# Mixing product and output projection placed earlier in TensorE's half batch, and x2, a and their statistics taken by VectorE directly behind the subtraction

## Chip, core, metric

One core of a Trainium2 chip runs one program. The metric is device time in microseconds for one execution, the median of several. All data is float32 in HBM at the start and at the end; the input is 32 batches of 256 tokens of 128 numbers.

## What is computed

A transformer layer with latent attention, two layer norms inside the feed-forward part, and a mixture of experts. Cut to what matters:

```python
def _L0_attn_ref(x, ...):                 # per batch: T=256, 8 heads, 2 groups, latent 32
    q, k, v = ...                         # k and v through a 32-wide latent
    scores = q . k * scale, causal
    probs = softmax(scores)
    return (probs @ v) @ wo

def _L0_ffn_ref(x, ...):
    n = layer_norm(x, g1, be1)
    x = x + n + (n @ mix_w + mix_b)
    res = x
    n = layer_norm(x, g2, be2)
    topw, topi = top_k(softmax(n @ router_w), 2)
    y = sum over the 2 chosen experts of topw * (silu(n @ w1[e] + b1[e]) @ w2[e] + b2[e])
    return res + y

x = layernorm(x + _L0_attn_ref(x, ...))
x = layernorm(x + _L0_ffn_ref(x, ...))
```

## The kernel before, in words

The kernel has three stages: attention with the router (to about 550 us), the experts over blocks of 256 gathered rows, and a last norm. The change touches the first stage only.

This stage is a software pipeline over the 32 batches. Every engine has a function `step(b)`, and `in_fours` runs it from b = -2 to b = 39: the first and the last steps written out, steps 12 to 27 in a counted loop of four steps a turn. Each engine has one queue in program order; all ordering between engines is by semaphores written by hand. In one step the engines work on several batches: scores and softmax of b and b+1, the sums of b-1, the output projection of b-2, the norm and the mixing product of b-3, the router of b-4. The routing of a pair of batches (thirty small VectorE operations, list `ROUTE`) is spread over two steps: pieces 0, 1 and 2 to 16 in an even step, 17 and 18 to 29 in an odd one.

The scores of one group of four heads fill four PSUM banks (`X`), and there is only one such set. So a step has two halves, one per group: TensorE writes the scores, VectorE takes the maxima (L1045, L1046), VectorE and ScalarE subtract them into SBUF (L1055, L1057, L909), TensorE transposes the differences (L670), ScalarE takes the exponentials (L899), TensorE multiplies by the values (L685) and by ones (L689).

The other four banks are a ring. `RING` (L311) names, in the order of TensorE's program, which product lies in which: entry i lies in bank i mod 4, and `ring_free` lets TensorE write an entry when the readers of the entry four places before are done. `readers` (L314) names them: for m1 that VectorE has taken x2 (`b_dve`), for wvo that it has taken a (`a_dve`), and in even steps also that the ranks are copied (`r_dve`, piece 17, at the head of VectorE's next step); for pv and k, v, q, xt, x2t, ct a copy of ScalarE; for v also the logits on VectorE.

The softmax sums go a long way: ScalarE copies them with the values product (L925), SyncE writes them to memory and reads them back in another layout (L376, L378), VectorE takes reciprocals (L1064), SyncE writes these (L381) and then broadcasts them with four transfers into `rec_bc` (L386), and VectorE multiplies by them in the next step (`latents`, ylT, L1070). Behind the broadcasts in SyncE's queue stand the loads of xr (L391) and xq (L372) and the next sums.

GpSimd takes from VectorE the statistics of a and of x2 (L1091) and makes cen (L529), r2 and its companions (L534 to L541), rs1 (L548), x12 (L551), x1 (L556) and x1c (L559); the indirect transfers of the routed rows (L513) stand between these. x2 needs x1c. In the order of its queue, VectorE's step before the change is:

```python
                maxes(b.shift(1), 0)
                subtract(b.shift(1), 0)
                reciprocals(b.shift(-1))
                router(b.shift(-4), b)
                second_norm(b.shift(-3), b)
                first_norm(b.shift(-2), b)
```

Ahead of these stand, in the same step, routing pieces 0, 1 or 17, `maxes(b, 1)`, `subtract(b, 1)`, `latents(b - 2)` and the routing pieces 2 to 16 or 18 to 29. `router` makes the logits (L1080) and waits for ScalarE's copy of v; `second_norm` takes x2 (L1102) and its statistics, `first_norm` a (L1111) and its statistics (`stats`, L1088 and L1091).

Of the kernel before, what the change touches and what calls it, by code (L numbers as in the profile page):

```python
# [10 lines left out]
ALU = mybir.AluOpType  # L11
# [3 lines left out]
P = 128  # L15
# [65 lines left out]
def build(nc, x, wq, wk_down, wv_down, wk_up, wv_up, wo, g1, be1, mix_w, mix_b, g2, be2, router_w, w1, b1, w2, b2, out):  # L81
# [3 lines left out]
    QT = T // P  # L85
# [18 lines left out]
    with ExitStack() as ctx:  # L104
# [81 lines left out]
        ve1 = sb("ve1", [P, 2, QT], part=attention)  # L186
        rs1 = sb("rs1", [P, 2, QT], part=attention)
        ve2 = sb("ve2", [P, QT], part=attention)
        r2 = sb("r2", [P, QT], part=attention)
        mr2 = sb("mr2", [P, QT], part=attention)  # L190
        nb2 = sb("nb2", [P, QT], part=attention)
        x1 = sb("x1", [P, QT, D], part=attention)
# [115 lines left out]
        CONSTS = 28  # L308
        LAG = dict(before=2, after=8, first=3)

        RING = ("f0 f1 k pv f2 q x2t ct", "f0 f1 pv f2 v m1 xt wvo")  # L311
        RING = [(name, half) for half in range(2) for name in RING[half].split()]

        def readers(name, half, b):  # L314
# [134 lines left out]
        def _(pool):  # L449
# [68 lines left out]
            def step(b):  # L518
                even = b.parity == 0
                q = b.pair_shift(-4)  # L520
                if even:
                    fetch(q)
                c, old = b.shift(-3), b.shift(-4)
                if c.exists():

                    wait(pool, a_dve, c.n(A_DVE, 5))
                    wait(pool, ct_done, c.n(1))
                    wait(pool, a_pool, c.n(A_POOL))
                    pool.tensor_tensor(cen[:], a_sb[:], mv1[:, :, 0].unsqueeze(2).broadcast_to([P, QT, D]),  # L529
                                       ALU.subtract).then_inc(a_pool, 1)  # L530
                if old.exists():

                    wait(pool, b_dve, old.n(B_DVE, 6))
                    pool.tensor_scalar(ve2[:], mv2[:, :, 1], EPS, None, ALU.add, ALU.bypass).then_inc(b_pool, 1)  # L534
                    wait(pool, b_pool, old.n(B_POOL, 1))
                    wait(pool, z2_done, old.n(1))
                    pool.tensor_tensor(r2[:], ve2[:], half_neg[:, 0:QT], ALU.pow).then_inc(b_pool, 1)
                    wait(pool, b_pool, old.n(B_POOL, 2))
                    pool.tensor_tensor(mr2[:], mv2[:, :, 0], r2[:], ALU.mult).then_inc(b_pool, 1)
                    wait(pool, b_pool, old.n(B_POOL, 3))  # L540
                    pool.tensor_scalar(nb2[:], mr2[:], -1.0, None, ALU.mult, ALU.bypass).then_inc(b_pool, 1)  # L541
                enqueue(q, range(0, 2) if even else range(5, 6))
                if c.exists():
                    pool.tensor_scalar(ve1[:, 0], mv1[:, :, 1], EPS, None, ALU.add, ALU.bypass).then_inc(a_pool, 1)
                    pool.tensor_scalar(ve1[:, 1], mv1[:, :, 1], 1.0 + EPS, EPS * EPS, ALU.mult, ALU.add
                                       ).then_inc(a_pool, 1)
                    wait(pool, a_pool, c.n(A_POOL, 3))
                    pool.tensor_tensor(rs1[:].rearrange("p k t -> p (k t)"), ve1[:].rearrange("p k t -> p (k t)"),  # L548
                                       half_neg[:, 0:2 * QT], ALU.pow).then_inc(a_pool, 1)
                if old.exists():  # L550
                    pool.tensor_tensor(x12[:, bass.ds(old.n(QT), QT), :], x1[:], x2[:], ALU.add).then_inc(b_pool, 1)  # L551
                if c.exists():
                    wait(pool, a_pool, c.n(A_POOL, 4))
                    if old.exists():
                        wait(pool, b_pool, old.n(B_POOL, 5))
                    pool.tensor_tensor(x1[:], cen[:], rs1[:, 0].unsqueeze(2).broadcast_to([P, QT, D]),  # L556
                                       ALU.mult).then_inc(a_pool, 1)
                    wait(pool, a_pool, c.n(A_POOL, 5))
                    pool.tensor_tensor(x1c[:], x1[:], c1[:].unsqueeze(1).broadcast_to([P, QT, D]),  # L559
                                       ALU.add).then_inc(a_pool, 1)  # L560
                enqueue(q, range(2, 5) if even else range(6, 8))
# [35 lines left out]
        def _(pe):  # L597
# [203 lines left out]
            def step(b):  # L801
                scores(b, 1)
                fill(b, 0, 0)
                fill(b, 0, 1)
                keys(b.shift(1), b)
                values(b.shift(-1), 1, b)
                fill(b, 0, 2)
                queries(b.shift(1), b)
                x2_to_columns(b.shift(-4), b)
                centred_to_columns(b.shift(-3), b)  # L810

                scores(b.shift(1), 0)
                fill(b, 1, 0)
                fill(b, 1, 1)
                values(b, 0, b)
                fill(b, 1, 2)
                values_and_logits(b.shift(1), b.shift(-4), b)
                mixed(b.shift(-3), b)
                x_to_columns(b.shift(2), b)
                project_out(b.shift(-2), b.pair_shift(-3) if b.parity == 0 else None, b)  # L820
                if isinstance(b.group, int) and NB <= b.off < NB + EXPERTS * FT // 8:
                    fold_b1(b.off - NB)

# [58 lines left out]
        def _(act):  # L882
# [44 lines left out]
            def step(b):  # L927
                c, p = b.shift(1), b.shift(1).parity
                exps(b, 0, 0)
                exps(b, 0, 1)  # L930
                move(c, k_read, b, "k", 0, k_sb[:, p].rearrange("p g t -> p (g t)"), k_done, s_done, c.n(8, -8))
                subtract(b, 1)
                q = b.pair_shift(-3)
                if q.exists() and b.parity == 0:
                    wait(act, r_dve, q.n(R_DVE, 2))
                    nc.scalar.activation(expd[:], shifted[:], ACT.Exp).then_inc(r_act, 1)
                keep_values(b.shift(-1), 1, b)
                exps(b, 0, 2)
                move(c, q_read, b, "q", 0, q_sb[:, p].rearrange("p g t -> p (g t)"), q_done, s_done, c.n(8, -8))
                d = b.shift(-4)  # L940
                move(d, x2t_read, b, "x2t", 0, x2T[:], x2t_done, lg_done, d.n(1))
                d = b.shift(-3)
                move(d, ct_read, b, "ct", 0, cenT[:], ct_done, m1_done, d.n(1))
                d = b.shift(-4)
                if d.exists():
                    wait(act, b_pool, d.n(B_POOL, 4))
                    for t in range(QT):
                        ins = nc.scalar.activation(rows_all[:, bass.ds(d.n(QT, t), 1), 0:D], x2[:, t:t + 1], ACT.Identity,
                                                   bias=nb2[:, t:t + 1], scale=r2[:, t:t + 1])
                    ins.then_inc(z2_done, 1)  # L950

                exps(b, 1, 0)
                exps(b, 1, 1)
                subtract(b.shift(1), 0)
                keep_values(b, 0, b)
                exps(b, 1, 2)
                move(c, v_read, b, "v", 1, v_sb[:, p].rearrange("p t g l -> p (t g l)"), v_done, pv_done, c.n(8, -8))
                d = b.shift(2)
                move(d, xt_read, b, "xt", 1, xT[:], xt_done, v_done, d.n(1))
# [45 lines left out]
        def _(dve):  # L1005
# [66 lines left out]
            def router(c, b):  # L1072
                if c.exists():
                    if b.shift(1).exists():
                        wait(dve, v_read, b.shift(1).n(1, 1))
                    wait(dve, lg_done, c.n(1, 1))
                    wait(dve, b_pool, c.n(B_POOL, 2))
                    for t in range(QT):
                        at = 2 * GROUPS * LAT + t * EXPERTS
                        ins = v.scalar_tensor_tensor(logits[:, c.parity, t], ring("v", 1, b)[:, at:at + EXPERTS],  # L1080
                                                     r2[:, t:t + 1], rb[:], ALU.mult, ALU.add)
                    ins.then_inc(lg_read, 1)

            def stats(src, st, mv, done, value):
# [8 lines left out]
            def second_norm(c, b):  # L1093
                if c.exists():
# [6 lines left out]
                    for t in range(QT):  # L1101
                        v.scalar_tensor_tensor(x2[:, t], o[:, t * P:(t + 1) * P], rs1[:, 1, t:t + 1], x1c[:, t],  # L1102
                                               ALU.mult, ALU.add).then_inc(b_dve, 1)
                    stats(x2, st2, mv2, b_dve, lambda k: c.n(B_DVE, 2 + k))

            def first_norm(c, b):
                if c.exists():
# [2 lines left out]
                    wait(dve, a_pool, c.n(A_POOL, 3 - A_POOL))  # L1110
                    v.tensor_tensor(a_sb[:], ring("wvo", 1, b)[:, 0:T].rearrange("p (t d) -> p t d", t=QT),  # L1111
                                    xr[:, c.parity], ALU.add).then_inc(a_dve, 1)
                    stats(a_sb, st1, mv1, a_dve, lambda k: c.n(A_DVE, 1 + k))

            down8 = iota_down[:].unsqueeze(1).broadcast_to(small)
# [68 lines left out]
            def step(b):  # L1184
# [13 lines left out]

                maxes(b.shift(1), 0)
                subtract(b.shift(1), 0)  # L1200
                reciprocals(b.shift(-1))
                router(b.shift(-4), b)
                second_norm(b.shift(-3), b)
                first_norm(b.shift(-2), b)

            in_fours(dve, NB, step, **LAG)

# [130 lines left out]
```

## Time and profile before

| | |
|---|---|
| median of 3 runs | 914.0 us (912.45 to 915.15) |
| the profiled execution | 914.19 us, its span 912.4 us |
| mean granted TensorE clock | 0.908 |
| busy, share of the span | TensorE 78%, VectorE 68%, ScalarE 57%, GpSimd 55% |
| chain that ended last | TensorE 39%, VectorE 20%, issue 17%, ScalarE 9%, GpSimd 7%, DMA 4% |

In the rows below, PE is TensorE, PEld its weight load, DVE VectorE, ACT ScalarE, POOL GpSimd and SPq SyncE's DMA queue. Times are microseconds from the start of the span; L with a number is a line of the kernel. Shares are averages over three stages with different limits, so what the attention stage does is read from its own windows and its timeline. Within it, the reduces L1045 are a good ruler: there are two per step.

### The profile page before, as it was taken

The numbers are of one execution on the slowest core, as the hardware profiler recorded it, in microseconds if no ns is written. First come the engines' busy times: TensorE is split into PE (matmuls) and PEld (weight loads), VectorE is DVE, ScalarE is ACT, GpSimd is POOL, SyncE is SP. The second block draws the span as 40 slices with busy tenths as digits, with TensorE's granted clock in tenths as the row PEclk, the third lists the DMA queues.
The fourth block names the chain that finished last, engine by engine and source line by source line (L and its number), as shares of the span: only waits on it lengthen the run. The fifth ranks groups of instructions, "written<-read, shape, count | busy, mean of one in ns | idle before, by whom it ended". The sixth has DMA issues, their size and how long they took to land.

```text
span 912.4 us, 28775 instructions
## 1 busy us (share of the span) xinstructions
PE 713.6 (78%) x8257; PEld 620.2 (68%) x8258; DVE 621.8 (68%) x2211; ACT 519.1 (57%) x1295; POOL 498.2 (55%) x728
## 2 busy tenths in 40 slices
PE   5886999998989898989897650699999999992000
PEld 4665777776767676767676540699999999992000
DVE  2443688888787878788887457376776777674564
ACT  1474667666665666666665121566666666761433
POOL 2001435676666665666667777255555555555453
PEclk9999999999999999999999755799999999997555
DMA  4017111222121211212111103222222222222554
GB/s 122 19 27 232 50 38 45 68 57 62 48 63 49 59 54 51 56 55 56 54 56 49 45 24 95 61 77 76 68 79 73 79 69 71 71 75 75 172 174 138
DMA packets 95484, 65.99 MB, mean 72 GB/s; under 512 B 19779, under 2 KB 84906, under 8 KB 95417
## 3 DMA queue, kind: packets, MB, share of 16 engines
q1 hardware_dynamic: 86712, 48.09, 19.7%
q0 software_dynamic: 8704, 17.06, 5.7%
q8 instruction: 35, 0.57, 0.3%
q14 instruction: 33, 0.26, 0.1%
HBM read 41.18 MB, written 24.97 MB: 72 GB/s over the span
## 4 chain that ended last, share of the span: by engine, by line
PE 39%; DVE 20%; issue 17%; ACT 9%; POOL 7%; DMA 4%; SPq 2%; DVEq 1%; POOLq 0%; ACTq 0%
PE bank L863 13%; PE scores L851 4%; PE scores L852 4%; PE scores L853 4%; DVE negm L1046 3%; PE bank L670 3%; ACT diff L909 3%; POOL queue_scratch L513 2%; DVE st L1088 2%; DMA yv<-y_scratch 2%; PE scores L645 2%; PE bank L839 2%; PE bank L685 2%; ACT ys L925 2%; DVE x L1102 1%
## 5 line engine op out<-in xcount | busy, mean ns | idle before, releaser
L572 POOL DMA_INDIRECT y_scratch<-yb,dest x144 | 140.4, 975 | 121.6 <-DVE gate_b L1267 96.2
L899 ACT ACTIVATE probsT<-bank 128x512 f32<-128x512 f32 x192 | 110.7, 609 | 116.0 <-PE bank L670 116.0
L979 ACT ACTIVATE hT<-scores,b_cur 128x256 f32<-128x256 f32 x288 | 113.2, 475 | 76.8 <-PE scores L853 75.7
L863 PE MATMUL bank<-w_sb,hT 128*128 x1152 | 140.2, 275 | 0.0
L863 PEld LDWEIGHTS bank<-w_sb,hT 128*128 128x128 f32 x1152 | 134.2, 192 | 0.0
L670 PE MATMUL bank<-ident,diff 128*128 128x128 f32 x768 | 115.9, 289 | 7.5 <-DVE x L1102 7.4
L909 ACT ACTIVATE diff<-scores,negm 128x256 f32<-128x256 f32 (+1 forms) x256 | 86.8, 423 | 41.9 <-DVE negm L1046 41.9
L529 POOL TENSOR_TENSOR cen<-a_sb,mv 128x256 f32<-128x256 f32 x32 | 19.6, 612 | 160.8 <-DVE mv L1091 160.8
L1045 DVE TENSOR_REDUCE negm<-scores 128x4 f32<-128x1024 f32 x64 | 78.0, 1219 | 37.4 <-PE scores L655 36.8
L670 PEld LDWEIGHTS bank<-ident,diff 128*128 128x128 f32 x768 | 84.9, 145 | 24.1 <-issue 12.7
L851 PE MATMUL scores<-zT_hi,w_cur 128*128 128x256 f32 x288 | 87.7, 304 | 0.2
L852 PE MATMUL scores<-zT_lo,w_cur 128*128 128x256 f32 x288 | 81.9, 284 | 0.0
L853 PE MATMUL scores<-zT_hi,w_cur 128*128 128x256 f32 x288 | 81.4, 283 | 0.0
L513 POOL DMA_INDIRECT queue_scratch<-stage,slots x64 | 66.3, 1036 | 20.5 <-issue 20.5
L513 POOL DMA_INDIRECT queue_scratch<-rows_all,slots x64 | 65.5, 1024 | 20.4 <-issue 19.9
L645 PE MATMUL scores<-k_sb,q_sb 32*128 32x256 f32 x512 | 47.1, 436 | 33.3 <-ACT q_sb L919 31.2
L685 PE MATMUL bank<-probsT,v_sb 128*32 128x256 f32 (+1 forms) x1024 | 68.2, 339 | 2.3 <-DVE a_sb L1111 1.8
L1273 DVE CAST w_cur<-w_sb 128x512 fp32r x72 | 32.9, 457 | 51.3 <-ACT hT L979 32.5
L689 PE MATMUL bank<-probsT,ones_col 128*32 128x256 f32 (+1 forms) x1024 | 66.0, 330 | 0.0
L998 ACT ACTIVATE o_sb<-acc,nb,r 128x128 f32<-128x128 f32 x64 | 26.3, 482 | 58.1 <-POOL nb L591 58.1
L851 PEld LDWEIGHTS scores<-zT_hi,w_cur 128*128 128x128 f32 x288 | 55.4, 192 | 0.9 <-issue 0.6
L852 PEld LDWEIGHTS scores<-zT_lo,w_cur 128*128 128x128 f32 x288 | 55.7, 193 | 0.0
(197 smaller groups left out, 1723.9 us busy)
## 6 DMA issues: line engine op xcount, KB each, us to landing
xb<-queue_scratch SPq DMA_DIRECT2D x72, 132.0 KB, 2.2
rec_bc<-recips_scratch SPq DMA_DIRECT2D x128, 64.0 KB
yv<-y_scratch SPq DMA_DIRECT2D x32, 256.0 KB, 3.2
xq<-in_L_attn_x SPq DMA_DIRECT2D x32, 128.0 KB, 2.3
xr<-in_L_attn_x SPq DMA_DIRECT2D x32, 128.0 KB, 2.3
out<-o_sb SPq DMA_DIRECT2D x16, 256.0 KB, 2.2
y_scratch<-yb,dest POOLq DMA_INDIRECT x144
queue_scratch<-pad_rows SPq DMA_DIRECT2D x16, 132.0 KB, 2.7
```

Source lines behind the costliest of these rows:

```text
L513: pool.indirect_dma_start(out=queue_d, out_offset=bass.IndirectOffsetOnAxis(ap=slots[:, q.parity, k, t:t + 1], axis=0), in_=row, in_offset ...
L572: pool.indirect_dma_start(out=y_d, out_offset=bass.IndirectOffsetOnAxis(ap=dest[:, p, m:m + 1], axis=0), in_=yb[:, p, m, :], in_offset=Non ...
L670: ins = tr(o[:, r * P:(r + 1) * P], diff[:, g, r, at:at + P], ident[:])
L685: mm(o[LAT * r:LAT * (r + 1), at:T], v_sb[:, p, n, g, :], pt, start=first, stop=not first, skip_group_check=True)
L851: mm(o, hi, zT_hi[:, p], start=True, stop=False)
L852: mm(o, hi, zT_lo[:, p], start=False, stop=False)
L853: ins = mm(o, lo, zT_hi[:, p], start=False, stop=True)
L863: ins = mm(bank[4 + p][:, m * P:(m + 1) * P], hT[:, p, f, m * P:(m + 1) * P], w2_sb[:, bass.ds(e, 1), f, :].rearrange("p e d -> p (e d)"), ...
L899: nc.scalar.activation(probsT[:, g, f].rearrange("p r k -> p (r k)"), ring(f"f{f}", g, c)[:], ACT.Exp).then_inc(exp_done, 1)
L909: ins = nc.scalar.activation(diff[:, g, r, at:at + n], X[:, r, at:at + n], ACT.Identity, bias=negm[:, g, t, r:r + 1])
L979: nc.scalar.activation(hT[:, p, f, :], bank[2 * p + f // 2][:, (f % 2) * BLOCK:(f % 2 + 1) * BLOCK], ACT.Silu, bias=b1_cur[:, p, f:f + 1]) ...
L1045: v.tensor_reduce(negm[:, g, 1], X[:, :, 0:T], axis=AX.X, op=ALU.max, negate=True)
```

## The change

TensorE's step does the mixing product and the output projection (with the rank products of an even step) ahead of the second values product, and the ring's second half is reordered to match: four places behind x2t and ct there are now m1 and wvo, behind m1 comes v, and behind wvo comes xt (before, they were pv, f2, xt and wvo in these two banks). VectorE's step takes x2 and a right after the second subtraction, then the statistics of both (`both_stats`), then the reciprocals and the logits. r2 gets two halves by parity, since the logits now read it after GpSimd may write the next one. Every function called is one that the kernel had, or is in the diff.

```diff
-        r2 = sb("r2", [P, QT], part=attention)
+        r2 = sb("r2", [P, 2, QT], part=attention)
...
-        RING = ("f0 f1 k pv f2 q x2t ct", "f0 f1 pv f2 v m1 xt wvo")
+        RING = ("f0 f1 k pv f2 q x2t ct", "f0 f1 m1 wvo pv f2 v xt")
...
-                    pool.tensor_tensor(r2[:], ve2[:], half_neg[:, 0:QT], ALU.pow).then_inc(b_pool, 1)
+                    pool.tensor_tensor(r2[:, old.parity], ve2[:], half_neg[:, 0:QT], ALU.pow).then_inc(b_pool, 1)
                     wait(pool, b_pool, old.n(B_POOL, 2))
-                    pool.tensor_tensor(mr2[:], mv2[:, :, 0], r2[:], ALU.mult).then_inc(b_pool, 1)
+                    pool.tensor_tensor(mr2[:], mv2[:, :, 0], r2[:, old.parity], ALU.mult).then_inc(b_pool, 1)
...
                 fill(b, 1, 0)
                 fill(b, 1, 1)
+                mixed(b.shift(-3), b)
+                project_out(b.shift(-2), b.pair_shift(-3) if b.parity == 0 else None, b)
                 values(b, 0, b)
                 fill(b, 1, 2)
                 values_and_logits(b.shift(1), b.shift(-4), b)
-                mixed(b.shift(-3), b)
                 x_to_columns(b.shift(2), b)
-                project_out(b.shift(-2), b.pair_shift(-3) if b.parity == 0 else None, b)
...
-                    stats(x2, st2, mv2, b_dve, lambda k: c.n(B_DVE, 2 + k))
...
+
+            def both_stats(c, old):
+                if old.exists():
+                    stats(x2, st2, mv2, b_dve, lambda k: old.n(B_DVE, 2 + k))
+                if c.exists():
                     stats(a_sb, st1, mv1, a_dve, lambda k: c.n(A_DVE, 1 + k))
...
                 maxes(b.shift(1), 0)
                 subtract(b.shift(1), 0)
+                second_norm(b.shift(-3), b)
+                first_norm(b.shift(-2), b)
+                both_stats(b.shift(-2), b.shift(-3))
                 reciprocals(b.shift(-1))
                 router(b.shift(-4), b)
-                second_norm(b.shift(-3), b)
-                first_norm(b.shift(-2), b)
```

The two other readers of r2 (ScalarE's z2, L948, and the logits, L1080) take the half of their batch's parity.

## Rows read from the trace of the kernel before

**Rows 1.** Stage table: window, length, busy time per engine, clock, DMA share, GB/s
```profile
core 0: us, PE busy (x) PEld busy (x) DVE busy (x) ACT busy (x) POOL busy (x), PEclk, DMA share, GB/s
99.85:206.55 106.70, 99.24 (x1418) 80.77 (x1416) 86.53 (x271) 73.09 (x183) 59.08 (x96) 1.00 0.19 52
206.55:448.06 241.51, 216.40 (x2994) 171.07 (x2992) 195.81 (x608) 156.46 (x393) 159.22 (x248) 0.99 0.19 54
448.06:490.58 42.52, 38.64 (x558) 30.84 (x556) 35.39 (x117) 28.83 (x74) 30.41 (x46) 1.00 0.20 55
```

**Rows 2.** VectorE's waits in the counted loop: total us, times, longest
```profile
DVE logits L1080 <- ACT v_sb L919: 22.9, 16, 2.4
```

**Rows 3.** VectorE's timeline, unrolled steps: start us, us, line, operation, idle before
```profile
167.06 0.68 DVE L1070 TENSOR_TENSOR ylT<-rec_bc,ys 128x512 f32<-128x512 f32 x1
...
170.57 1.22 DVE L1045 TENSOR_REDUCE negm<-scores 128x4 f32<-128x1024 f32 x1 [0.20 <-PE scores L655]
...
173.37 0.24 DVE L1064 RECIPROCAL recips<-sums 128x16 f32<-128x16 f32 x1
174.95 0.36 DVE L1080 SCALAR_TENSOR_TENSOR logits<-bank,r,rb 128x8 f32<-128x8 f32 x2 [1.34 <-ACT v_sb L919]
175.22 0.60 DVE L1102 SCALAR_TENSOR_TENSOR x<-bank,rs,x1c 128x128 f32<-128x128 f32 x2
...
177.74 0.25 DVE L1091 BATCH_NORM_AGGREGATE mv<-st 128x2 f32<-128x6 f32 x2
...
178.21 1.22 DVE L1045 TENSOR_REDUCE negm<-scores 128x4 f32<-128x1024 f32 x1
...
181.00 0.68 DVE L1070 TENSOR_TENSOR ylT<-rec_bc,ys 128x512 f32<-128x512 f32 x1
...
184.87 1.22 DVE L1045 TENSOR_REDUCE negm<-scores 128x4 f32<-128x1024 f32 x1
```

**Rows 4.** VectorE's timeline, counted loop: the last of the twelve pieces
```profile
258.46 0.76 DVE L1162 COPY rows_all<-top_w 128x8 f32 x1
```

**Rows 5.** VectorE and SyncE's queue: the round trip of the reciprocals
```profile
497.82 0.25 DVE L1064 RECIPROCAL recips<-sums 128x16 f32<-128x16 f32 x1 [1.15 <-DMA sums<-sums_scratch]
...
503.31 0.69 DVE L1070 TENSOR_TENSOR ylT<-rec_bc,ys 128x512 f32<-128x512 f32 x1 [0.55 <-DMA rec_bc<-recips_scratch]
...
161.48 3.23 SPq L386 DMA_DIRECT2D rec_bc<-recips_scratch  x4
...
175.28 1.71 SPq L386 DMA_DIRECT2D rec_bc<-recips_scratch  x4
```

**Rows 6.** TensorE's timeline: scores and the x transposes
```profile
169.37 0.71 PE L645 MATMUL scores<-k_sb,q_sb 32*128 32x256 f32 x8 [0.93 <-ACT q_sb L919]
...
188.71 0.38 PE L701 MATMUL bank<-ident,xq 128*128 128x128 f32 x2
```

**Rows 7.** GpSimd's timeline: cen and the 256-wide operations behind it
```profile
178.37 0.61 POOL L529 TENSOR_TENSOR cen<-a_sb,mv 128x256 f32<-128x256 f32 x1 [2.56 <-DVE mv L1091]
...
185.74 0.73 POOL L551 TENSOR_TENSOR x<-x 128x256 f32<-128x256 f32 x1
...
187.44 0.73 POOL L559 TENSOR_TENSOR x1c<-x,c 128x256 f32<-128x256 f32 x1 [0.18 <-POOL x L556]
...
192.66 0.61 POOL L529 TENSOR_TENSOR cen<-a_sb,mv 128x256 f32<-128x256 f32 x1 [0.68 <-DVE mv L1091]
...
198.90 0.72 POOL L551 TENSOR_TENSOR x<-x 128x256 f32<-128x256 f32 x1
```

**Rows 8.** GpSimd and VectorE side by side in an early even step
```profile
126.09 0.76 POOL L551 TENSOR_TENSOR x<-x 128x256 f32<-128x256 f32 x1
...
126.30 0.60 DVE L1139 SCALAR_TENSOR_TENSOR gate<-first_hot,gate 128x32 f32<-128x32 f32 x1
...
127.16 0.53 DVE L1141 TENSOR_TENSOR equal<-gate,top_w 128x32 f32<-128x32 f32 x1
...
128.17 0.42 DVE L1144 TENSOR_TENSOR second_hot<-iota_down,rank 128x32 f32<-128x32 f32 x1
```

**Rows 9.** VectorE's timeline in the drain: x2 of batch 28
```profile
499.67 0.61 DVE L1102 SCALAR_TENSOR_TENSOR x<-bank,rs,x1c 128x128 f32<-128x128 f32 x2 [1.00 <-PE bank L776]
```

More of the change, by code:

```diff
@@ L948, in step @@
                         ins = nc.scalar.activation(rows_all[:, bass.ds(d.n(QT, t), 1), 0:D], x2[:, t:t + 1], ACT.Identity,
-                                                   bias=nb2[:, t:t + 1], scale=r2[:, t:t + 1])
+                                                   bias=nb2[:, t:t + 1], scale=r2[:, d.parity, t:t + 1])
                     ins.then_inc(z2_done, 1)
@@ L1080, in router @@
                         ins = v.scalar_tensor_tensor(logits[:, c.parity, t], ring("v", 1, b)[:, at:at + EXPERTS],
-                                                     r2[:, t:t + 1], rb[:], ALU.mult, ALU.add)
+                                                     r2[:, c.parity, t:t + 1], rb[:], ALU.mult, ALU.add)
                     ins.then_inc(lg_read, 1)
```

## The prediction

> **What bounds the kernel now.** I read the stage table first, then the waits of VectorE (DVE) and its timeline over one even and one odd step, then SyncE's queue, TensorE and GpSimd (POOL) beside it. The edited loops fill the attention stage. The windows of [rows 1] run from a score reduce (L1045) to a score reduce: 7.5 steps before the counted loop (106.70 us, 14.23 a step), 16 in it (241.51, 15.09 a step), 3 behind it (42.52, 14.17). The clock there is 0.99 to 1.00, so no reserve lies in it. No engine is full: VectorE is busy 195.81 of 241.51 us, TensorE 216.40 with overlapping matmuls. Most of VectorE's idle is one wait: 22.9 us in 16 steps, 1.43 a step, at the logits for ScalarE's copy of v [rows 2]. In that time x2, a and the statistics could be taken, and they are in VectorE's queue behind it. This is the gain that the diff can bring.
>
> I call M0 the start of the reduce L1045 for group 0 and M1 that for group 1; M1 is the first of the two in the code's step, but I count a step from M0 to M0. On VectorE [rows 3]: M0 at 170.57, the reciprocal 2.80 later, x2 at 175.22, the last aggregate ends at 177.99, M1 at 178.21, ylT at 181.00 (2.79 behind M1), fifteen routing pieces, M0 again at 184.87.
>
> **The change part by part.**
> Removed: no arithmetic. r2 in two halves costs nothing: same instructions, 128x2 each.
>
> VectorE. x2, both a and the statistics now stand between the subtraction and the reciprocal. From x2's start to the last aggregate's end they took 177.99 - 175.22 = 2.77 us [rows 3]; interleaved I take 2.7. Logits then find v_sb already copied, and the idle 1.3 to 1.4 us is gone from the way to M1: M0 to M1 becomes 7.64 - 1.34 = 6.3 here [rows 3].
>
> But the reciprocal itself moves back: its end was at M0 + 2.80 + 0.24 = 3.04 and is now at M0 + 2.80 + 2.7 + 0.24 = 5.75. Behind it hangs a round trip through memory: SyncE writes the reciprocals, waits, issues four broadcasts (1.71 us, [rows 5]), and VectorE's ylT in the next step waits for all. Where nothing hid it, ylT began at 503.31, after a reciprocal that ended at 497.82 + 0.25 = 498.07: 5.24 us [rows 5]. Before the change ylT came 181.00 - 173.61 = 7.39 us behind the reciprocal [rows 3], so the trip had 2.15 us to spare. The shift of 2.7 is more than that, and the shorter way to M1 takes cover away too: ylT could start at M0 + 6.3 + 2.8 = 9.1 and its data come at M0 + 5.75 + 5.25 = 11.0. ylT stalls for about 1.9 us, and the routing pieces and M0 are queued behind it. The broadcasts' issue varies: 1.71 us mostly, once 3.23 [rows 5]; for the trip I take 5.25, with 5.0 and 5.6 as ends.
>
> So a step has a new closed loop: M0, subtraction, norms, reciprocal, trip, ylT, routing, M0. The two parities differ only in the last term: ylT to M0 takes 184.87 - 181.00 = 3.87 with the fifteen pieces, 170.57 - 167.06 = 3.51 with the twelve [rows 3]. Unrolled: 5.75 + 5.25 + 3.69 = 14.69, against 14.2 now. Steps of the counted loop are 0.9 longer now; 0.3 of that is one copy of the twelve pieces that takes 0.76 us there [rows 4] and 0.17 unrolled, in about every other step. Of the other 0.6, waits written into the loop's code, most lie between M0 and M1, which the trip now covers, and I take 0.15 (an estimate) into the closed loop: 14.84 against 15.09.
>
> Neighbours. POOL's chain hangs on the last aggregate: cen starts about 0.4 behind it, and its three 256-wide tensor operations L551, L556, L559 start 185.74 - 178.37 = 7.37 us after cen in one parity and 198.90 - 192.66 = 6.24 in the other, and end 187.44 + 0.73 - 185.74 = 2.43 later [rows 7]. The aggregate is at M0 + 5.5, so these three run from M0 + 13.3 or 12.1 on. The routing pieces follow ylT, at M0 + 11.65, for 3 us. They meet in every step, and both are tied to the same aggregate, so jitter does not part them. What a meeting costs is in [rows 8]: with L551 at 126.09 and its two followers, VectorE's small operations with two SBUF inputs took 0.60, 0.53 and 0.42 in place of 0.19, together 0.98 us. Before the change the full triple shows in this one step; else one stretched piece in half of the steps. I add 1.0 per step, bounds 0.5 (some pieces are reduces, which show no stretch) and 1.5. The old stretched copy is not counted again: it is one of these.
> The Trainium skill has a rule that speaks against this change (SBUF — State Buffer, "SBUF: two separate sides"): the port pair that VectorE and GpSimd share is locked by whichever starts first for its whole instruction, also against a VectorE operation with two SBUF inputs. By that rule at its worst the three would hold VectorE for nearly all of their 2.4 us in each step, 1.4 more than I take, which would give 938 + 26 x 1.4 = 974 us. The stretched pieces agree with it in kind, and 0.98 is their measured price.
>
> TensorE. m1 (4 matmuls), wvo (8) and, in even steps, the two rank matmuls go ahead of the values product. wvo needs ylT and ranks need both_hot, ready by about M0: no new wait of weight. The ring turns: logits/v now wait until x2 is read out of the bank (VectorE at M0 + 3.5; TensorE gets there at about M0 + 4.3 or later): nothing. The x transposes now take wvo's bank, and in an even step that bank is only free after the rank copy, which stands at the head of VectorE's next step, behind reciprocal and logits: about M0 + 6.3. Today TensorE is at these transposes (0.38 us) at 188.71, 3.84 behind M0 at 184.87. It will be at the scores behind them at about M0 + 6.9; the reduce follows a score product by 170.57 - 169.37 = 1.20 [rows 3, 6], so M1 is at 8.1 and ylT due at 10.9. The trip gives 11.0. So this new wait takes away all that the even step could gain, but costs nothing on top of the loop.
> x2 needs POOL's x1c, written by L559, which ends at M0 + 15.7 at the latest, when x2 is due at the next M0 + 2.8, 18.5: no wait. SyncE: behind the later broadcasts stand xr, xq and the next sums transfers; after a trip's broadcasts, issued by M0 + 5.75 + (175.28 + 1.71 - 173.61) = 9.1, these two cost some 0.9 (an estimate from the 0.4 of one broadcast) and end at M0 + 10.0; ScalarE writes the next sums behind its own part of the next subtraction, not before M1 + 2.8: just enough.
>
> Outside the steps. At the end x2 no longer waits behind the reciprocal, whose sums come late, and the logits; it began at 499.67, and then for m1 [rows 9]. About 1.5 us gained, kept through the drain, where the chain over POOL rules. At the start norms no longer stand behind the one reciprocal that waits for the weight transfers, and the early reciprocals come later: 0 taken, 3 either way.
>
> Sum: 26 steps. 10 unrolled x (14.69 + 1.0 - 14.2) = 14.9; 16 in the loop x (14.84 + 1.0 - 15.09) = 12.0; drain -1.5; the first two of these steps have no routing: -1. Together +24. The profiled run's own time is 914.19 (span 912.4 and 1.8 around it); the median is 914.0. Predicted: 938 us.
>
> **The rivals.**
> 1. Loop and port meetings as above: 938, by its bounds 26 x (-0.25 - 0.5) = -20 and 26 x (0.35 + 0.2) = +14: 918 to 952. Chance 0.66.
> 2. The loop binds but POOL's operations slip past the routing pieces (0 to 0.3 a step). For it: until now they mostly missed. Against it: both hang on the same aggregate. 914 + 4.9 - 4.0 - 2.5 = 912 without any, 920 with 0.3. Chance 0.17.
> 3. The other side, faster: the trip is hidden anyway. It decides at a trip of 9.1 - 5.75 = 3.4 us: then ylT runs about when it is due and only the even step's x transposes are late. Odd-to-even halves gain 1.2 us, 13 times: -16, so 898. Against it: 5.24 us where it was seen uncovered, and four issues alone take 1.71. Chance 0.08.
> 4. Worse: broadcasts stretched as in the 3.23 us issue in every step (+1.5 x 26), or x2 late for x1c because the meetings stretch POOL too: 955 to 975. Chance 0.09.
>
> **How the numbers follow.** The likeliest is 938. The range 915 to 952 takes in case 1 but for its edges and most of case 2. A measurement of this kernel tells about 0.3% from no change, 2.7 us. Faster: case 3 and a quarter of case 2, 0.12. Within 0.3%: 0.07, all of case 2. Slower: 0.81.
>
> **What would show it.** In the profile after: the wait of ylT (L1070's successor) for the broadcasts in nearly every step, 1 to 2 us; reciprocal end to ylT 5.0 to 5.6; no idle at the logits; small routing pieces of 0.4 to 0.75 us under L551 to L559's successors; in even steps TensorE waiting at the x transposes for the rank copy; steps of 15.6 to 15.9 in the counted loop. Wrong, if ylT shows no wait, or if the steps come out below 15.

## The result, and the profile after

| | before | after |
|---|---|---|
| median | 914.58 us (912.45 to 915.67) | 940.94 us (940.27 to 941.58) |
| ratio, 95% interval | | 1.0291 (1.0270 to 1.0313) |
| profiled execution, its span | 914.19, 912.4 | 940.27, 938.5 |
| mean granted TensorE clock | 0.908 | 0.886 |

The kernel became 26.4 us slower. The page's summary of the chain that ended last shows the kind of it: DMA had 4% of the span and SyncE's queue (SPq) 2%, and now the three steps of the reciprocals' trip stand among its largest entries.

```profile
PE 40%; DVE 22%; issue 14%; DMA 11%; SPq 5%; POOL 4%; ACT 3%; DVEq 1%; POOLq 0%; ACTq 0%
PE bank L863 14%; DMA rec_bc<-recips_scratch 4%; PE scores L851 4%; PE scores L852 4%; PE scores L853 4%; DMA recips_scratch<-recips 3%; PE bank L670 3%; SPq L386 3%; DVE st L1088 2%; PE scores L645 2%; DVE negm L1046 2%; DMA yv<-y_scratch 2%; POOL queue_scratch L513 2%; PE bank L839 2%; PE bank L711 2%
```

The stage table of after, between the same score reduces as [rows 1] (TensorE's busy time first, the granted clock third from the end):

```profile
97.11:215.41 118.30, 104.03 (x1409) 84.81 (x1410) 90.56 (x271) 73.92 (x181) 57.89 (x96) 0.94 0.16 44
215.41:470.04 254.63, 220.65 (x2994) 177.15 (x2992) 202.49 (x608) 158.96 (x392) 160.67 (x247) 0.95 0.19 52
470.04:517.31 47.27, 40.75 (x562) 32.98 (x561) 38.04 (x116) 29.52 (x73) 29.83 (x46) 0.96 0.17 50
```

Against [rows 1] that is +11.6 us in 7.5 unrolled steps, +13.1 in the 16 of the counted loop and +4.75 in the last 3; the first window starts 2.7 earlier. Together 26.7; behind the steps about 0.6 comes back. The clock is the second thing to see: 0.94 to 0.96 where it was 0.99 to 1.00.

The waits of VectorE and TensorE in the counted loop of after (total us, times, longest). The wait at the logits [rows 2] has no row any more; four others stand in its place, and in the kernel before none of the four has a row there:

```profile
DVE negm L1045 <- PE scores L655: 21.0, 12, 2.7
DVE ylT L1070 <- DMA rec_bc<-recips_scratch: 10.3, 8, 1.8
...
PE bank L701 <- DVE ranks L1150: 13.3, 8, 1.9
...
PE bank L749 <- DVE both_hot L1149: 6.6, 8, 1.5
```

VectorE's timeline of after over one step and its ends, with two of GpSimd's three 256-wide operations:

```profile
285.43 0.69 DVE L1070 TENSOR_TENSOR ylT<-rec_bc,ys 128x512 f32<-128x512 f32 x1 [1.14 <-DMA rec_bc<-recips_scratch]
...
289.69 1.23 DVE L1045 TENSOR_REDUCE negm<-scores 128x4 f32<-128x1024 f32 x1
...
294.83 0.25 DVE L1091 BATCH_NORM_AGGREGATE mv<-st 128x2 f32<-128x6 f32 x2 [0.15 <-DVE st L1088]
295.06 0.25 DVE L1064 RECIPROCAL recips<-sums 128x16 f32<-128x16 f32 x1
295.33 0.36 DVE L1080 SCALAR_TENSOR_TENSOR logits<-bank,r,rb 128x8 f32<-128x8 f32 x2
295.66 0.22 DVE L1150 COPY ranks<-bank 128x64 f32<-128x64 f32 x1
297.60 1.23 DVE L1045 TENSOR_REDUCE negm<-scores 128x4 f32<-128x1024 f32 x1 [1.71 <-PE scores L655]
...
300.72 0.69 DVE L1070 TENSOR_TENSOR ylT<-rec_bc,ys 128x512 f32<-128x512 f32 x1
...
301.67 0.71 POOL L551 TENSOR_TENSOR x<-x 128x256 f32 x1
301.75 0.72 DVE L1154 TENSOR_TENSOR_SCAN totals<-keep,counts 128x32 f32<-128x32 f32 x1
...
303.37 0.73 POOL L559 TENSOR_TENSOR x1c<-x,c 128x256 f32<-128x256 f32 x1 [0.18 <-POOL x L556]
303.49 0.67 DVE L1160 TENSOR_TENSOR picked<-first_hot,place 128x32 f32<-128x32 f32 x1
...
305.67 1.23 DVE L1045 TENSOR_REDUCE negm<-scores 128x4 f32<-128x1024 f32 x1
```

Read it against [rows 3]. The last aggregate ends at M0 + 5.4, the reciprocal at M0 + 5.62 (295.06 + 0.25 - 289.69), logits follow without idle. Then VectorE stands still for 1.71 us, until TensorE has written scores that it began late, behind the rank copy: M1 is at M0 + 7.91. ylT begins 5.41 behind the reciprocal's end, with its data just there; in the half before, at 285.43, it waited 1.14. Of the routing pieces, those that fall under a GpSimd operation end within 0.1 us of its end (302.47 beside 302.38, 304.16 beside 304.10).

The chain of waits through the same step, in order of time (start, us, what), closes the loop that the prediction speaks of:

```profile
295.06 0.26 DVE recips L1064
295.43 1.41 DMA recips_scratch<-recips
297.20 0.32 SPq L386
...
298.50 2.20 DMA rec_bc<-recips_scratch
```

But not every step's chain goes that way. The 16 steps of the counted loop, M0 to M0, fall in two kinds: eight take 15.03 to 15.20 us, and eight take 15.98 to 17.84. In the five longest of these (16.77, 16.61, 17.68, 16.70, 17.84) the granted clock fell. Around one of them, windows (us, busy time of TensorE, weight loads, VectorE, ScalarE, GpSimd, clock, DMA share, GB/s) and TensorE with VectorE's reduce:

```profile
386.80:390.20 3.40, 2.75 (x36) 2.15 (x37) 0.65 (x5) 0.37 (x1) 1.99 (x5) 0.52 0.13 36
390.20:393.60 3.40, 3.40 (x16) 2.57 (x18) 3.28 (x6) 1.19 (x2) 3.04 (x5) 0.50 0.46 140
393.60:397.00 3.40, 3.38 (x44) 2.34 (x43) 3.00 (x11) 3.24 (x8) 2.87 (x4) 0.98 0.00 0
```

```profile
297.38 1.09 PE L670 MATMUL bank<-ident,diff 128*128 128x128 f32 x8
...
387.45 0.68 PE L701 MATMUL bank<-ident,xq 128*128 128x128 f32 x2 [1.58 <-DVE ranks L1150]
389.87 1.97 PE L670 MATMUL bank<-ident,diff 128*128 128x128 f32 x8
390.06 1.23 DVE L1045 TENSOR_REDUCE negm<-scores 128x4 f32<-128x1024 f32 x1 [2.74 <-PE scores L655]
...
398.90 1.22 DVE L1045 TENSOR_REDUCE negm<-scores 128x4 f32<-128x1024 f32 x1 [1.07 <-PE scores L655]
```

TensorE idled 1.58 us for the rank copy (up to 387.45), and the clock of this window and the next is 0.52 and 0.50, the lower of its two levels (1.2 in place of 2.4 GHz): eight transposes (L670) took 1.97 us, at full clock 1.09, and the next reduce waited 2.74 us for its scores. ylT then found its data there (392.94, no wait), and M0 at 398.90 waited 1.07 us more for TensorE: this step is set by TensorE's row of products behind the rank copy, not by the round trip. Between M0 of batch 5 and M1 of batch 31 two such stretches begin in the kernel before, nine in the kernel after (one more already runs at M0 of batch 5).

### The profile page after: what moved, and what is told of

Its sections match the earlier page's. It is cut to its first block, busy times and chain, and to the rows that moved or that the text cites. A ratio compares the mean times of both kernels' runs of the same rounds, so it can differ in the third digit from the quotient of the medians.

```text
span 938.5 us, 28747 instructions
## 1 busy us (share of the span) xinstructions
PE 723.1 (77%) x8257; PEld 631.9 (67%) x8258; DVE 636.5 (68%) x2211; ACT 523.2 (56%) x1295; POOL 496.3 (53%) x728
## 4 chain that ended last, share of the span: by engine, by line
PE 40%; DVE 22%; issue 14%; DMA 11%; SPq 5%; POOL 4%; ACT 3%; DVEq 1%; POOLq 0%; ACTq 0%
PE bank L863 14%; DMA rec_bc<-recips_scratch 4%; PE scores L851 4%; PE scores L852 4%; PE scores L853 4%; DMA recips_scratch<-recips 3%; PE bank L670 3%; SPq L386 3%; DVE st L1088 2%; PE scores L645 2%; DVE negm L1046 2%; DMA yv<-y_scratch 2%; POOL queue_scratch L513 2%; PE bank L839 2%; PE bank L711 2%
## 5 line engine op out<-in xcount | busy, mean ns | idle before, releaser
L670 PE MATMUL bank<-ident,diff 128*128 128x128 f32 x768 | 119.9, 296 | 0.1
L670 PEld LDWEIGHTS bank<-ident,diff 128*128 128x128 f32 x768 | 88.6, 149 | 16.6 <-issue 12.7
L645 PE MATMUL scores<-k_sb,q_sb 32*128 32x256 f32 x512 | 49.6, 457 | 27.5 <-ACT q_sb L919 24.8
```

Source lines behind the costliest of these rows:

```text
L645: mm(X[:, r, 0:T], q_sb[lat, p, g, P:T], k_sb[lat, p, g, :], start=True, stop=False, skip_group_check=True)
L670: ins = tr(o[:, r * P:(r + 1) * P], diff[:, g, r, at:at + P], ident[:])
```

## The experiments

Unless said otherwise an edit is made to the kernel after; a ratio is to the kernel before, measured beside it on the same chip. There it took 914.3 us beside a to d, 913.5 beside e to h and 911.7 beside i to k, so that differences of medians between these groups can be off by 1 to 3 us; the ratios are not. All kernels compute the whole result; two (e and f) have a transfer more.

| kernel | median us | ratio (95%) | us per step, counted loop |
|---|---|---|---|
| before | 914.58 | | 15.09 |
| after | 940.94 | 1.0291 (1.0270 to 1.0313) | 15.91 |
| a_recip_first | 909.07 | 0.9945 (0.9928 to 0.9963) | 14.86 |
| b_ranks_early | 935.92 | 1.0244 (1.0223 to 1.0265) | 15.70 |
| c_both | 898.49 | 0.9821 (0.9804 to 0.9839) | 14.51 |
| d_pool_later | 936.94 | 1.0255 (1.0232 to 1.0278) | 15.72 |
| e_trip_after | 975.32 | 1.0698 (1.0656 to 1.0741) | 17.12 |
| f_trip_before | 922.55 | 1.0107 (1.0076 to 1.0137) | 15.15 |
| g_recip_first_ranks_behind_a | 879.08 | 0.9627 (0.9598 to 0.9657) | 13.53 |
| h_trip_alone | 918.65 | 1.0083 (1.0049 to 1.0117) | 15.04 |
| i_all | 905.86 | 0.9920 (0.9897 to 0.9943) | 14.61 |
| j_ranks_behind_a_alone | 933.50 | 1.0227 (1.0207 to 1.0246) | 15.73 |
| k_vector_alone | 993.61 | 1.0891 (1.0867 to 1.0915) | 17.80 |

**Is the round trip on the path? A second transfer in it, after and before.** The reciprocals are written twice, one behind the other, ahead of the broadcasts; e does this to the kernel after, f the same to the kernel before.

```diff
+                    sp.dma_start(again_d.rearrange("r g t -> (r g t)").rearrange("(p s) -> p s", p=P), recips[:]
+                                 ).then_inc(S["again"], 16)
+                    wait_apart(sp, S["again"], c.n(16, 16), S["apart_sp"])
...
-                    wait(dve, rec_out, c.n(16))
+                    wait(dve, S["again"], c.n(16))
```

> The changed kernel with one more transfer in series in the round trip: SyncE writes the reciprocals a second time to another place and waits for that before it broadcasts. That adds about 1.65 us to the trip and nothing else on any engine. Closed-loop theory: the trip is on the path of every step, so 26 steps and more become longer by 1.65 each, less what the rank wait of the even steps now hides nothing of: plus 40 to 50 us, 980 to 990. Rival (rank wait and clock set the time, trip hidden): within 5 us of 941.

> The same extra transfer in series in the kernel before. There the trip had about 2.2 us to spare (unrolled steps 7.4 us for 5.2), so the 1.65 us are hidden but for a few steps in which the broadcasts run late: 914 to 919 us. If it were on the path there too, it would be 955.

SyncE's queue and VectorE in e (the added lines shift the numbers: L382 is the old L381, L390 the old L386, and VectorE's are four higher):

```profile
306.36 0.25 DVE L1068 RECIPROCAL recips<-sums 128x16 f32<-128x16 f32 x1
306.71 0.34 SPq L382 DMA_DIRECT2D recips_scratch<-recips  x1
308.20 0.32 SPq L385 DMA_DIRECT2D again_scratch<-recips  x1
309.82 1.71 SPq L390 DMA_DIRECT2D rec_bc<-recips_scratch  x4
...
313.60 0.69 DVE L1074 TENSOR_TENSOR ylT<-rec_bc,ys 128x512 f32<-128x512 f32 x1 [0.29 <-DMA rec_bc<-recips_scratch]
```

A row of the waits in f's counted loop, from 220 to 440 us:

```profile
DVE logits L1084 <- ACT v_sb L923: 19.7, 14, 2.5
```

In the counted loop of e the extra transfer lengthened the trip by about 1.45 us, to 6.4 to 6.6 in most steps (6.99 in the one shown). The kernel after lost 34 us by it (37 by the ratios, 1.070 against 1.029), its counted loop 1.21 a step. That is a little less than expected. The kernel before lost 9, where 5 at most was expected: nothing in the counted loop (15.15 against 15.09), where f still waits for v at the logits and never for the broadcasts; its unrolled steps lost 0.6 to 1.0. So the trip binds after the change and was covered in the counted loop before it. Not all of e's loss is the trip itself: its steps in the loop take 17.0 to 17.6 us, each second one has two stretches of half clock, and the granted clock there is 0.90 against 0.95.

In four of f's steps ahead of the loop ylT does wait for the broadcasts, up to 1.7 us. What used up the cover there was the added write: in these steps the broadcasts start 4.6 to 5.7 us behind the reciprocal's end, in most others of f 3.1 to 3.6, so it took about 3 to 4 us in place of 1.45, and the trip 7.9 to 9.1. A short transfer can be that slow there; the cause is open (below).

**What if only the reciprocal's place is undone?** One line of a:

```diff
                 subtract(b.shift(1), 0)
+                reciprocals(b.shift(-1))
                 second_norm(b.shift(-3), b)
                 first_norm(b.shift(-2), b)
                 both_stats(b.shift(-2), b.shift(-3))
-                reciprocals(b.shift(-1))
```

> The changed kernel with one line moved: the reciprocals again directly behind the subtraction, ahead of x2 and a. Closed-loop theory: the reciprocal ends at M0 + 3.05, its data are back at M0 + 8.3, before ylT is due (9.1), so ylT waits no more. Left over are the bank wait of the x transposes for the rank copy in even steps and part of the port meetings. Unrolled pair of steps 28.3 us, counted-loop pair about 28.9: 900 to 906 us. Rival (the rank wait on TensorE and the clock it costs set the time): nothing changes, 935 or more.

909.07 us: 32 faster than after and 0.5% faster than before, 3 us short of the 900 to 906 that was expected. No ylT waits for the broadcasts in the counted loop. That is the change's loss and 5 us more, from one line that costs 0.25 us of VectorE either way. What kept it from more is the rank copy: TensorE still waited 10.6 us, 8 times, at the x transposes, and six stretches of half clock stood in the steps.

**The other half of the diff.** k leaves VectorE's new order and gives TensorE its old one: the ring, shown here, and the calls in its step.

```diff
-        RING = ("f0 f1 k pv f2 q x2t ct", "f0 f1 m1 wvo pv f2 v xt")
+        RING = ("f0 f1 k pv f2 q x2t ct", "f0 f1 pv f2 v m1 xt wvo")
```

> VectorE's new order alone, with TensorE's order and the ring of before. VectorE now waits for m1 and wvo, which come at the end of TensorE's half: a begins at about M0 + 5.4 in place of 3.5, so the reciprocal ends at M0 + 7.65 and its data are back at 12.9. Closed loop 12.9 + 3.7 = 16.6 us a step, with port meetings up to 17.6: 955 to 990 us. Rival (the trip is not what sets the step): the logits' wait is all that counts and it is near 914 to 930.

VectorE's waits in its counted loop, from 220 to 440 us:

```profile
DVE a_sb L1110 <- PE bank L755: 24.9, 12, 3.1
DVE ylT L1070 <- DMA rec_bc<-recips_scratch: 19.6, 12, 2.3
```

a now waits for the projection, 2.1 us each time, the reciprocal stands behind a, and the loop grows by about as much: 17.80 a step, 993.61 us, a little above the 955 to 990 that was expected. TensorE's part of the diff is what makes VectorE's order bearable. It isn't free of blame: the x transposes wait for the rank copy because the new ring puts xt four places behind wvo. TensorE's part with VectorE's old order was not run, so what it does alone is not shown.

**The rank copy and TensorE's wait.** b takes the copy behind the statistics, c does that and puts the reciprocal first, j takes the copy directly behind a, g does that with the reciprocal first. All four take it out of the odd step. The lines that j adds:

```diff
                 first_norm(b.shift(-2), b)
+                if even:
+                    route(q, 17, 18)
                 both_stats(b.shift(-2), b.shift(-3))
```

> The changed kernel with routing piece 17 (the rank copy) moved from the head of the odd step to the even step, directly behind the statistics, so that the x transposes find their bank free sooner. Closed-loop theory: the even step gets ylT at M0 + 11.0 with or without the rank wait, so only the dips of the clock may go: 925 to 940 us, and ylT now waits for the broadcasts in even and odd steps alike. Rival (the rank wait sets the even step): 13 even steps give back 1.9 us each, about 915.

> Both edits: reciprocals directly behind the subtraction and the rank copy in the even step behind the statistics. Closed-loop theory: with the trip hidden and no bank wait VectorE's own queue sets the step, about 13.0 us unrolled and 13.4 in the counted loop: 875 to 890 us, the upper end if GpSimd's chain to x1c gets late (its work of a pair is about 25.4 us). Rival (port meetings set the time): they move nearer to the routing pieces, and it stays above 900.

> The changed kernel with the rank copy directly behind a in the even step and nothing else. In b_ranks_early the copy ended at M0 + 5.7 and TensorE still waited. Here it ends at M0 + 4.2, before TensorE needs the bank, and neither the wait nor the stretches at the lower clock that follow it should be left. The closed loop through the round trip and the port meetings stay: 15.6 to 15.7 us a step: 928 to 936 us. If the clock alone made the difference to before it would be below 920.

> Reciprocals first as in a_recip_first, and the rank copy directly behind a, ahead of the statistics, so that it ends at M0 + 4.1, before TensorE comes to the x transposes (M0 + 4.5). In c_both it ended at M0 + 5.6 and TensorE still waited 0.8 to 0.95 us in each even step. Expected: no wait of TensorE for the ranks, fewer stretches at the lower clock, M0 to M1 6.4 in both parities: 26 steps, 13 of them shorter by 0.8: 885 to 892 us. If the wait was not what let the clock fall, the stretches stay and it is 893 to 898.

With the reciprocal late, the copy's place matters little: b 935.92, j 933.50, 5 and 7 us below after, and ylT waits for the broadcasts oftener in the counted loop (15.7 us, 14 times, and 25.6, 15 times, where after has 10.3, 8 times). The trip takes over, and the stretches of half clock stay: j's expectation, that none would be left, was wrong. With the reciprocal first it matters much. c, at 898.49, missed its 875 to 890: behind the statistics the copy is still late for the transposes (7.6 us, 8 times), and five stretches of half clock are left. In g it isn't. The stage table of g, for the counted loop:

```profile
199.94:416.47 216.53, 204.65 (x2993) 168.41 (x2992) 192.03 (x608) 159.28 (x392) 161.97 (x247) 1.00 0.22 61
```

Its timeline of VectorE and TensorE:

```profile
291.57 0.24 DVE L1064 RECIPROCAL recips<-sums 128x16 f32<-128x16 f32 x1
...
292.50 0.21 DVE L1150 COPY ranks<-bank 128x64 f32<-128x64 f32 x1
293.24 0.39 PE L701 MATMUL bank<-ident,xq 128*128 128x128 f32 x2
...
297.66 0.68 DVE L1070 TENSOR_TENSOR ylT<-rec_bc,ys 128x512 f32<-128x512 f32 x1
```

The clock is 1.00, the transposes L701 have no wait, and ylT comes 5.85 us behind the reciprocal's end and waits for nothing. 879.08 us, 6 below what was expected and 3.7% below the kernel before: the fastest of all, by two moved calls. From a to g is 30 us (29 by the ratios) for the place of one 0.22 us copy.

j tells one thing more. It has no wait for the ranks, and yet twelve stretches of half clock. TensorE idles before the router's product instead:

```profile
311.29 0.61 PE L733 MATMUL bank<-rgc,x2T 128*128 128x8 f32 x4 [1.62 <-DVE x L1102]
...
314.16 1.97 PE L670 MATMUL bank<-ident,diff 128*128 128x128 f32 x8
```

So the clock doesn't depend on which wait it is. Idles like these were followed by half clock in many of the steps, wherever the step had them.

**The meetings with GpSimd.** d lets GpSimd issue more of the indirect transfers ahead of its three wide operations and fewer behind them, so that they come later and miss the routing pieces; h is j with that edit, i is g with it.

```diff
-                enqueue(q, range(0, 2) if even else range(5, 6))
+                enqueue(q, range(0, 3) if even else range(5, 8))
...
-                enqueue(q, range(2, 5) if even else range(6, 8))
+                enqueue(q, range(3, 5) if even else range(8, 8))
```

> The changed kernel, with three of GpSimd's indirect transfers ahead of its 256-wide operations in every step (before two and one), so that these start about 1.3 to 2.6 us later behind the same aggregate, when the routing pieces are mostly over. Same work, same counts. If the meetings at the shared port cost what the stretched pieces show (0.5 to 1.3 us a step on the closed loop), the time falls to 915 to 928 us and the pieces show 0.19 again. If they cost nothing on the path, 940 stays. If x1c gets too late for x2 it is slower, up to 955.

> The changed kernel with its reciprocals where they are, but without its other two costs: rank copy directly behind a (no bank wait in even steps), and three indirect transfers of GpSimd ahead of its 256-wide operations (few port meetings). What is left is the loop through the round trip alone, 14.7 us a step unrolled and 14.85 in the counted loop: 912 to 920 us, with ylT waiting for the broadcasts in every step. If this comes out below 905, the trip is not what replaced the gain.

> g_recip_first_ranks_behind_a (879.1 us) with three of GpSimd's indirect transfers ahead of its 256-wide operations. Closed loops gone, VectorE's own queue sets the step at 13.5 us in the counted loop. If the port meetings still cost something there, this gains up to 8 us (871); but x1c comes 1.3 to 2.6 us later behind the same aggregate and x2 needs it 13.0 + 2.8 - 5.75 = 10.0 us behind the aggregate, when it is ready at 11.5 or later: more likely x2 waits for x1c and it is slower, 885 to 905.

d missed: 936.94 where 915 to 928 was expected. The meetings did go: the time that small pieces lost by them fell from about 0.9 us a step to 0.3, and one kind of step became 14.45 to 14.57 us. But the other kind became 16.4 to 16.5, where the quiet ones of after take 15.1, since there the rank copy sets the end and the clock falls behind it. TensorE in two neighbouring steps of d:

```profile
323.66 0.43 PE L701 MATMUL bank<-ident,xq 128*128 128x128 f32 x2 [1.58 <-DVE ranks L1150]
325.14 1.97 PE L670 MATMUL bank<-ident,diff 128*128 128x128 f32 x8
...
340.06 1.09 PE L670 MATMUL bank<-ident,diff 128*128 128x128 f32 x8
```

h has neither the rank wait nor the meetings, and the reciprocal still late. It is the round trip by itself:

```profile
332.56 0.25 DVE L1064 RECIPROCAL recips<-sums 128x16 f32<-128x16 f32 x1
...
337.85 0.70 DVE L1070 TENSOR_TENSOR ylT<-rec_bc,ys 128x512 f32<-128x512 f32 x1 [1.01 <-DMA rec_bc<-recips_scratch]
341.75 1.23 DVE L1045 TENSOR_REDUCE negm<-scores 128x4 f32<-128x1024 f32 x1
...
347.25 0.25 DVE L1064 RECIPROCAL recips<-sums 128x16 f32<-128x16 f32 x1
```

5.04 from the reciprocal's end to ylT, 3.90 to M0, 5.75 to the next reciprocal's end: 14.69, the loop of the prediction. That the sum comes out to the hundredth is luck: the trip is 0.2 shorter than its term and the way from ylT to M0 0.2 longer, and in the other parity the reciprocal's end is at M0 + 5.6. ylT waits for the broadcasts in all 16 steps of the counted loop (25.3 us), and eleven of them take 14.4 to 14.6 from M0 to M0; the longer ones are at its start, with its two stretches of half clock. Against j, the same with the meetings, h is 15 us faster (13 by the ratios); that is what the meetings cost there, with what the clock loses beside them (TensorE idled less in h, and its clock was 0.98 in the counted loop). With the reciprocal first the same edit harms: i at 905.86 is 27 us slower than g, just above the 885 to 905 of its expectation. There x2 comes early and finds x1c not yet made (a row of the waits from 220 to 440 us):

```profile
DVE x L1102 <- POOL x1c L559: 11.2, 10, 1.4
```

## Why the prediction came out, and where it did not

The time, 940.9, lies 3 us from the 938 that was forecast, and rival 1 is what happened in kind: the trip became a closed loop and took the gain. Not every step of it held, and that the number came so near is in part luck: in the counted loop half of the steps were 0.7 us cheaper than forecast, and the five with half clock 0.8 to 2.0 dearer.

**The round trip.** Terms: the reciprocal's end at M0 + 5.75, measured 5.62; the trip 5.25, measured 4.9 to 5.2 in quiet steps of the counted loop; ylT due and its data come at the same time in the even step (10.9 against 11.0), measured 300.72 with no wait. Shown by e against f (34 us against 9 for the same edit), by a (its removal gives 32) and by h (the loop alone, 14.4 to 14.6 in most steps). The sign that was named, ylT waiting in nearly every step, held ahead of the loop; in it ylT waited in 8 steps of 16.

**The counted loop: right number, partly by another sum.** The forecast was 15.84 a step, the mean is 15.91. But the eight quiet steps average 15.10, by 5.62 + 5.1 + 4.4, and against 15.09 before they lose nothing (15.0, if the two steps of before with half clock are left out). The trip was put 0.15 too long and the reciprocal 0.13 too late, the estimate of 0.15 for the loop's own waits wasn't needed, and from ylT to M0 it was 4.4 in place of 4.69, as the meetings took less than 1.0. The 13.1 us came from elsewhere: 85.60 - 5 x 15.10 = 10.1 in the five steps with half clock, and 48.31 - 3 x 15.10 = 3.0 in three with a longer trip or with fuller meetings (1.3 in the step shown above). No step of the counted loop took the 15.6 to 15.9 that was named as a sign; 15.91 is a mean of 15.1 and of 16 to 17.8.

**The step that failed** is "this new wait takes away all that the even step could gain, but costs nothing on top of the loop". TensorE's wait for the rank copy was foreseen, with M1 at M0 + 8.1 (measured 7.91), and in the quiet steps it did hide behind the trip. What wasn't: TensorE's granted clock fell behind such waits, and then the next scores, the transposes and k's product run at half rate, and the step is 1.5 to 2.7 us longer than a quiet one. A sentence of the prediction said that no reserve lies in the clock; it should have asked what the change could lose there. The Trainium skill (TensorE: Matmul & The Clock Gate, Part 1: The HAM clock gate) says that a block which watches how busy TensorE is switches its clock between 1.2 and 2.4 GHz; the granted 0.50 and 1.00 agree with its two levels.

A second step failed beside it: "ranks need both_hot, ready by about M0: no new wait of weight". both_hot is the last routing piece behind the late ylT, and TensorE now waits for it in 8 steps of the loop (6.6 us, 1.5 at most) and in three ahead of it (0.9, 2.5 and 2.8 us); the kernel before has no such wait. VectorE did not have to wait for a by it, except once for 0.5 us, but it is a second idle of TensorE in the steps with the rank copy. What it does to the clock was not tried by itself.

**The unrolled steps.** Forecast +1.49 a step, measured (11.6 + 4.75) / 10.5 = 1.56. The sum behind it shifted too. Ahead of the loop ylT waited in both parities, the trip was 5.8 to 6.6 (behind the loop 5.6 to 5.7) and not 5.0 to 5.6, and in turn the reciprocal's end stood at M0 + 5.4. A step of the kernel after in which the broadcasts' issue was slow:

```profile
181.45 0.22 DVE L1064 RECIPROCAL recips<-sums 128x16 f32<-128x16 f32 x1
183.35 2.89 SPq L386 DMA_DIRECT2D rec_bc<-recips_scratch  x4
188.10 0.69 DVE L1070 TENSOR_TENSOR ylT<-rec_bc,ys 128x512 f32<-128x512 f32 x1 [2.74 <-DMA rec_bc<-recips_scratch]
```

The 3.23 us issue of [rows 5] was read as an exception ("once"). It wasn't one in the kernel before either: there four of the eight broadcasts between 100 and 206 us took 2.31 to 3.23, and in the kernel after four of the seven between 97 and 215 took 2.58 to 2.89. The issue is not the whole of it: at 150.52 it took 1.71 us in the kernel after, and the trip was still 6.61. Why it is so there and not in most of the counted loop was not tried.

**The meetings.** Foreseen in kind, 1.0 a step; measured about 1.0 and 1.3 by parity in the unrolled steps, 0.5 and 0.7 to 1.3 in the counted loop. The rule of the Trainium skill (SBUF — State Buffer, "SBUF: two separate sides") by its worst case (974 us) did not decide: a stretched piece ends with the GpSimd operation that it met (302.47 beside 302.38), as the rule says, but then the next ones get in ahead of GpSimd, and reduces with one input run beside it. About 1.3 lost of 2.4 us is the most in the steps looked at.

**Start and drain.** 0 and -1.5 forecast, -2.7 and -0.6 measured; neither was tested.

**Rivals.** The second, POOL slipping past, is h by its price (918.65 against 912 to 920), though h also lacks the rank wait. The third, a hidden trip, falls: it would have needed 3.4 us. Of the fourth, longer broadcasts came true ahead of the counted loop and in its first steps, and x2 waited for x1c only in i, with the reciprocal first and GpSimd's transfers moved.

## What to carry to other kernels

Work that fills an engine's idle time delays what stood behind it in that engine's queue. If the first link of a long trip over memory stands there, issue that link first: here one 0.25 us reciprocal, moved ahead of 2.5 us of work, is worth 32 us. Then look for the short copies that free a bank for TensorE (30 us more for a 0.22 us copy), since a wait of TensorE that looks covered can still cost its clock. And when one of several limits is removed alone, expect little (b, d, j: 4 to 7 us each); the same edit can be worth several times that once the others are gone, or harm (i).

## What was not expected of the hardware

TensorE's granted clock fell to half in stretches inside a stage in which it is busy 87% of the time: nine stretches in the steps of the kernel after and twelve in j, two in the kernel before, none in g. In the counted loop of after each of the five began within or soon after the 1.6 to 1.9 us idle for the rank copy, but the same idle in the other three such steps (296.02, 326.94, 357.31) was not followed by one. It does not take a particular wait: j idles at the router's product instead. What parts the idles that cost the clock from those that don't is open.

Ahead of the counted loop of after the four broadcasts took up to 2.9 us to issue and the trip 5.8 to 6.6; in the quiet steps of the counted loop it was 1.71 to 1.73 and 4.9 to 5.2. In f it was the added 8 KB write that was slow there. The cause is open.
